# Row scores in groups of four 128x128 blocks, a third of them without a seed, and a written order of steps

## The edit

The three groups of a unit become: the diagonal block of token tile 0 of four heads, the full block below it (tile 1 against keys 0 to 127) of four heads, and the diagonal block of tile 1 of four heads. The full blocks have no masked entry, so ScalarE seeds only groups 0 and 2, and TensorE writes group 1 with start=True on its first matmul. All row matmuls are 128 columns wide. The third group's maxima go to a tile of their own, `mx_own`; after each sixth reduction VectorE joins them with the second group's, and GpSimd waits for that join. The sorted ticks give way to a list that is written out in full, in which the steps of all kinds stand in a new order.

```diff
-ATTENTION = {
-    ("seed", 0): (-36, -37, -23, -31), ("rmax", 0): (-25, 9, -17, -16), ("row", 0): (-12, -16, -9, -12),
...
+TURNS = """
+bias ln_stats*2 ln_apply weights ln_apply xt weights xt proj.0.0.0.0123 proj.0.1.0.01 weights*2 proj.0.1.0.2
+weights proj.0.1.0.3 weights proj.0.0.1.0123 proj.0.1.1.0123 qkt.0.1.0 qkt.0.0.0 qkt.0.0.1 qkt.0.1.1
+proj.0.1.3.0123 proj.0.0.3.012 stack.0.0 stack.0.1 stack.0.2 stack.0.3 ln_stats*2 proj.0.1.2.012 weights
+proj.0.1.2.3 proj.0.0.3.3 proj.0.0.2.012 ln_apply*2 proj.0.0.2.3 xt*2 ln_stats*2 weights proj.1.0.1.01 stack.0.4
+proj.1.1.2.0 seed row*2 rmax seed gate_a rmax stack.0.5 proj.1.1.1.01 row rmax seed proj.1.0.1.23 row rmax row
...
+wo.3.1.0123
+"""
...
+    kinds["seed"] = [(n,) for n in range(3 * NB * NU) if n % 3 != 1]
...
-        row_seed = sb("row_seed", [P, 2, 512], BF16)
+        row_seed = sb("row_seed", [P, 512], BF16)
...
                 if kind == "msplit":
...
-                    pool.wait_ge(row_max, 6 * (s + 1))
+                    pool.wait_ge(max_joined, s + 1)
...
                     n = step[1]
                     if n == 0:
-                        act.wait_ge(row_seed_ready, 2)
-                    if n < 2:
+                        act.wait_ge(row_seed_ready, 1)
                         act.wait_ge(row_opened, 1)
-                    else:
+                    if n >= 2:
                         act.wait_ge(row_max, n - 1)
-                    nc.scalar.activation(row_bank[n % 2][:, :], row_seed[:, 0 if n % 3 == 0 else 1, :],
-                                         ACT.Copy).then_inc(row_seeded, 1)
+                    nc.scalar.activation(row_bank[n % 2][:, :], row_seed[:, :], ACT.Copy).then_inc(row_seeded, 1)
...
-                    t, h0, h1 = (0, o, o + 4) if i == 0 else (1, o + 2 * i - 2, o + 2 * i)
                     dve.wait_ge(row_full, n_ + 1)
-                    dve.tensor_reduce(m[:, h0:h1, t], row_bank[n_ % 2][:, :].rearrange("p (h n) -> p h n", h=h1 - h0),
+                    dve.tensor_reduce(mx_own[:, U // 2 % 2, o:o + 4] if i == 2 else m[:, o:o + 4, i],
+                                      row_bank[n_ % 2][:, :].rearrange("p (h n) -> p h n", h=4),
                                       AX.X, ALU.max).then_inc(row_max, 1)
+                    if n_ % 6 == 5:
+
+                        dve.wait_ge(row_max, n_ + 1)
+                        dve.tensor_tensor(m[:, :, 1], m[:, :, 1], mx_own[:, U // 2 % 2, :],
+                                          ALU.max).then_inc(max_joined, 1)
...
                     pe.wait_ge(stack_in[u], 96 * (b + 1))
-                    pe.wait_ge(row_seeded, n + 1)
-                    heads = range(4) if i == 0 else range(2 * i - 2, 2 * i)
-                    t = 0 if i == 0 else 1
-                    bank = row_bank[n % 2][:, :].rearrange("p (h n) -> p h n", h=len(heads))
-                    width = 512 // len(heads)
-                    for j, h in enumerate(heads):
-                        last = pe.matmul(bank[:, j, :], stack[0:96, 0, 4 * u + h, t * P:(t + 1) * P],
-                                         stack[0:96, 1, 4 * u + h, 0:width], start=False, stop=True,
-                                         skip_group_check=True)
+                    if i != 1:
+                        pe.wait_ge(row_seeded, n - (n + 1) // 3 + 1)
+                    elif n >= 2:
+
+                        pe.wait_ge(row_max, n - 1)
+                    t, kb = ((0, 0), (1, 0), (1, 1))[i]
+                    for h in range(4):
+                        last = pe.matmul(row_bank[n % 2][:, h * P:(h + 1) * P],
+                                         stack[0:96, 0, 4 * u + h, t * P:(t + 1) * P],
+                                         stack[0:96, 1, 4 * u + h, kb * P:(kb + 1) * P],
+                                         start=(i == 1 and h == 0), stop=True, skip_group_check=True)
                     last.then_inc(row_full, 1)
```

More of the change, by code:

```diff
@@ L33 @@
 MASK = -66504.0
-ATTENTION = {
-    ("seed", 0): (-36, -37, -23, -31), ("rmax", 0): (-25, 9, -17, -16), ("row", 0): (-12, -16, -9, -12),
[L40 to L44, removed]
[4 rows of a table removed]
-}
@@ L53 @@
[L53 to L89, removed]
@@ L92, in plan @@
-def plan(NB, NU):
[L99 to L105, removed]
-            else:
[L107 to L129, removed]
@@ new lines @@
+rmax proj.1.1.1.23 proj.1.1.2.12 seed*2 row rmax proj.1.1.2.3 proj.1.0.0.0 row msplit rmax row rmax seed
+proj.1.0.0.12 gate_b proj.1.0.0.3 mt seed row rmax proj.1.1.3.01 experts proj.1.1.3.23 row rmax seed
+proj.1.0.2.01 tt*2 row rmax seed proj.1.0.2.23 gmt row rmax proj.1.0.3.0 ln_apply proj.1.0.3.12 row*2 rmax
+msplit rmax stack.0.7 tt proj.1.0.3.3 seed*2 tt ln_apply xt mt tt proj.1.1.0.0 stack.0.6 row rmax row rmax seed
+tt proj.1.1.0.123 xt tt row tt rmax row rmax msplit qkt.1.0.0 seed pv qkt.1.1.1 ov qkt.1.1.0 qkt.1.0.1 tt*2 row
@@ new lines @@
+rmax proj.2.1.0.012 mt proj.2.1.0.3 seed tt*2 proj.2.0.0.0 row*2 proj.2.0.0.1 rmax proj.2.0.0.2 rmax ln_stats
+seed tt*2 row rmax row rmax proj.2.0.0.3 seed delta seed tt row rmax delta tt msplit stack.1.0 row proj.2.1.1.0
+row pv rmax*2 seed*2 ov row mt proj.2.0.1.0 stack.1.1 row rmax*2 row tt*2 seed ln_apply proj.2.1.1.12
+proj.2.0.1.1 row stack.1.2 rmax seed gate_a tt stack.1.3 tt row rmax*2 msplit seed proj.2.1.1.3 tt*2 pv tt*2 ov
+gate_b mt row rmax seed proj.2.0.1.23 row ln_stats rmax pv ov stack.1.5 row rmax proj.2.1.3.0 seed proj.2.1.3.1
@@ new lines @@
+stack.1.4 proj.2.1.3.23 tt*2 gmt otok.0.1.0 otok.0.1.1 row tt row rmax*2 msplit proj.2.1.2.012 seed proj.2.1.2.3
+ctxt.0.0.1 tt*2 row rmax otok.0.0.0 ln_apply row rmax mt proj.2.0.2.01 seed*2 proj.2.0.2.23 otok.0.0.1
+ctxt.0.0.0 tt row*2 tt rmax*2 stack.1.7 qkt.2.0.1 qkt.2.1.1 proj.2.0.3.01 seed proj.2.0.3.23 qkt.2.1.0 row*2
+qkt.2.0.0 rmax*2 msplit tt*2 stack.1.6 stack.2.0 seed wo.0.0.012 stack.2.2 wo.0.0.3 ctxt.0.1.0 tt row*2 rmax*2
+xt*2 stack.2.1 seed*2 pv tt row*2 mt rmax*2 ctxt.0.1.1 tt seed proj.3.0.0.0 proj.3.0.1.0 ov proj.3.0.1.1 row
@@ new lines @@
+stack.2.3 rmax row tt*2 seed proj.3.0.0.12 rmax msplit proj.3.0.1.2 tt stack.2.4 tt row rmax row rmax seed
+proj.3.0.1.3 proj.3.0.0.3 seed mt pv tt row tt ov stack.2.5 row rmax*2 seed wo.0.1.01 tt*2 gate_a row*2 wo.0.1.2
+rmax*2 msplit wo.0.1.3 seed row rmax row tt rmax seed tt pv seed row tt rmax otok.1.0.0 ov tt row stack.2.7 row
+rmax seed rmax proj.3.1.0.012 row gate_b seed rmax msplit mt row rmax proj.3.1.1.01 proj.3.1.0.3 proj.3.1.1.2
+seed row rmax seed tt*2 row rmax proj.3.1.1.3 mt pv tt stack.2.6 row tt rmax row rmax qkt.3.1.0 qkt.3.0.1
@@ new lines @@
+proj.3.1.3.01 seed*2 proj.3.1.3.23 tt qkt.3.1.1 row*2 qkt.3.0.0 stack.3.0 tt*2 stack.3.1 proj.3.0.2.012 rmax*2
+msplit ov proj.3.0.2.3 proj.3.1.2.0123 seed row rmax tt*2 stack.3.2 seed otok.1.1.0 row rmax delta*2 tt mt row
+pv rmax seed row rmax ctxt.1.0.0 seed tt*2 otok.1.1.1 otok.1.0.1 ov row*2 rmax*2 msplit proj.3.0.3.0 stack.3.3
+tt ctxt.1.0.1 tt seed proj.3.0.3.123 tt*2 row rmax row rmax seed pv ov row mt rmax row wo.1.0.01 rmax seed*2
+tt*2 row rmax msplit wo.1.0.2 row rmax tt*2 seed gmt stack.3.4 stack.3.5 row rmax seed wo.1.0.3 ctxt.1.1.0 tt
@@ new lines @@
+row tt rmax row mt rmax seed pv row rmax ctxt.1.1.1 tt seed tt row otok.2.0.0 ov wo.1.1.0 rmax stack.3.6
+wo.1.1.1 row rmax msplit tt*2 seed row stack.3.7 rmax seed wo.1.1.23 mt row*2 rmax*2 tt*2 seed pv ov row rmax
+tt*2 seed row rmax otok.2.1.0 otok.2.1.1 tt delta row msplit row tt*2 rmax*2 ctxt.2.0.0 pv seed*2 tt otok.2.0.1
+row rmax mt ctxt.2.0.1 tt*2 row wo.2.0.012 rmax seed tt row*2 rmax*2 msplit tt ov wo.2.0.3 ctxt.2.1.1 tt*2
+ctxt.2.1.0 pv mt gate_a tt gate_b ov tt delta wo.2.1.012 tt*2 wo.2.1.3 gmt tt*2 pv tt*2 ov otok.3.0.0 delta*2
@@ new lines @@
+otok.3.0.1 pv ov ctxt.3.0.0 otok.3.1.0 ctxt.3.1.0 otok.3.1.1 ctxt.3.0.1 wo.3.0.012 ctxt.3.1.1 wo.3.0.3
+wo.3.1.0123
+"""
+def plan(NB, NU):
+    kinds = {
+        "weights": [(0, i) for i in range(8)], "bias": [(0,)], "experts": [(0,)],
+    }
+    for kind in ("ln_stats", "ln_apply", "xt", "delta"):
+        kinds[kind] = [(b, t) for b in range(NB) for t in range(2)]
+    for kind in ("row", "rmax", "tt"):
+        kinds[kind] = [(n,) for n in range(3 * NB * NU)]
+    kinds["seed"] = [(n,) for n in range(3 * NB * NU) if n % 3 != 1]
+    for kind in ("msplit", "mt", "pv", "ov"):
+        kinds[kind] = [(s,) for s in range(NB * NU // 2)]
+    for kind in ("gate_a", "gate_b", "gmt"):
+        kinds[kind] = [(b,) for b in range(NB)]
+    in_turn = {kind: iter(args) for kind, args in kinds.items()}
+    order = []
+    for word in TURNS.split():
+        word, _, times = word.partition("*")
+        kind, *args = word.split(".")
+        if kind in in_turn:
+            order += [(kind,) + next(in_turn[kind]) for _ in range(int(times or 1))]
+        elif kind in ("proj", "wo"):
+            order += [(kind,) + tuple(int(i) for i in args[:-1]) + (int(k),) for k in args[-1]]
+        else:
+            order.append((kind,) + tuple(int(i) for i in args))
```

(7 more changed lines are left out.)

## What the kernel has to compute

```python
xn = layernorm(x)
q, k, v = split(xn @ qkv_w + qkv_b)           # per head; q and k then rotated (rope)
scores = q @ k.T * scale + (1 - causal) * -66504.0
ctx = softmax(scores) @ v
s = ctx @ out_w + out_b
gates = softmax over the top 2 of 4 router logits (xn @ router_w.T)
g = silu(sum_e gates_e * (xn @ A_e.T @ B_e.T) * LORA_SCALE)
return x + s * g
```

## The kernel as it stood

| | |
|---|---|
| time, median of 3 runs | 251.03 us (250.29 to 253.16) |
| profiled execution, own time | 252.79 us |
| its span | 251.0 us |
| granted TensorE clock, mean | 0.97 |
| TensorE (PE) busy | 220.1 us, 88% |
| VectorE (DVE) busy | 172.5 us, 69% |
| ScalarE (ACT) busy | 147.7 us, 59% |
| GpSimd (POOL) busy | 128.3 us, 51% |

### One profiled run, no edit

How to read it: one execution, slowest core, us unless ns; L and a number is a source line. 1 busy time by engine, 2 the same in 40 slices (tenths; PEclk the granted TensorE clock), 3 DMA queues, 4 the chain that set the end, 5 groups by cost and what they waited for, 6 DMA issues and landing times.

```text
span 251.0 us, 5362 instructions
## 1 busy us (share of the span) xinstructions
PE 220.1 (88%) x1792; PEld 164.4 (65%) x1792; DVE 172.5 (69%) x362; ACT 147.7 (59%) x294; POOL 128.3 (51%) x239
## 2 busy tenths in 40 slices
PE   7779699869686889999999999999999879978992
PEld 7657587645464567888668778786596446645671
DVE  6677953765498975668999656689985785851451
ACT  2560331548465974367978543589795898764420
POOL 7258873426275544636666445564664451654212
PEclk9999999999977999999999999999999999979798
DMA  7895015555403545530035455400345555011002
GB/s 241 280 406 198 3 29 104 100 100 102 75 4 63 102 85 103 95 67 4 2 71 101 86 133 124 85 3 2 68 89 96 124 134 95 2 46 44 3 0 84
DMA packets 15672, 22.29 MB, mean 89 GB/s; under 512 B 5150, under 2 KB 5150, under 8 KB 15646
## 3 DMA queue, kind: packets, MB, share of 16 engines
q1 hardware_dynamic: 14686, 21.75, 37.9%
q10 hardware_dynamic: 960, 0.21, 0.4%
HBM read 7.00 MB, written 2.10 MB: 36 GB/s over the span
## 4 chain that ended last, share of the span: by engine, by line
PE 45%; DVE 15%; SPq 13%; ACT 8%; issue 7%; POOL 7%; DMA 4%; POOLq 1%; ACTq 0%; DVEq 0%
SPq L371 12%; PE o_bank L871 8%; PE misc_bank L763 7%; PE misc_bank L764 6%; PE misc_bank L765 6%; PE t_bank L847 5%; PE row_bank L821 5%; DVE mx L686 4%; ACT probs L540 4%; ACT row_bank L528 2%; DVE part_rest L673 2%; POOL w_lo L427 2%; DMA stack<-in_w_all 2%; DVE parts L676 2%; PE misc_bank L880 2%
## 5 line engine op out<-in xcount | busy, mean ns | idle before, releaser
L686 DVE TENSOR_REDUCE mx<-row_bank 128x2 f32<-128x512 f32 (+1 forms) x96 | 64.4, 685 | 24.6 <-PE row_bank L821 24.2
L528 ACT ACTIVATE row_bank<-row_seed 128x512 f32<-128x512 bf16 x96 | 57.0, 607 | 25.5 <-DVE mx L686 25.2
L461 POOL TENSOR_SCALAR_AFFINE_SELECT probs<-probs 128x256 f32<-128x256 f32 (+1 forms) x96 | 45.1, 487 | 34.6 <-ACT probs L540 33.4
L540 ACT ACTIVATE probs<-t_bank 128x512 f32<-128x512 f32 x96 | 53.8, 602 | 1.4 <-PE t_bank L847 1.0
L763 PE MATMUL misc_bank<-w_hi,x_hi 128*128 128x512 f32 (+2 forms) x128 | 48.0, 375 | 3.6 <-issue 1.6
L821 PE MATMUL row_bank<-stack 96*128 96x128 bf16 (+1 forms) x256 | 36.8, 248 | 12.1 <-ACT row_bank L528 8.9
L764 PE MATMUL misc_bank<-w_lo,x_hi 128*128 128x512 f32 (+2 forms) x128 | 44.4, 347 | 0.0
L765 PE MATMUL misc_bank<-w_hi,x_lo 128*128 128x512 f32 (+2 forms) x128 | 44.4, 347 | 0.0
L847 PE MATMUL t_bank<-stack 99*128 99x256 bf16 (+1 forms) x256 | 33.9, 249 | 3.0 <-ACT probs L540 1.1
L821 PEld LDWEIGHTS row_bank<-stack 96*128 96x128 bf16 x256 | 16.7, 98 | 26.4 <-issue 22.3
L763 PEld LDWEIGHTS misc_bank<-w_hi,x_hi 128*128 128x128 f32 x128 | 24.2, 189 | 7.7 <-DVE rope_sin_part L640 2.1
(11 more groups left out here) (105 smaller groups left out, 339.2 us busy)
## 6 DMA issues: line engine op xcount, KB each, us to landing
stack<-parts SPq DMA_DIRECT2D x192, 64.0 KB, 2.3
stack<-in_w_all SPq DMA_DIRECT2D x4, 512.0 KB, 5.2
out<-fin SPq DMA_DIRECT2D x8, 256.0 KB, 2.2
xs<-in_x SPq DMA_DIRECT2D x3, 512.0 KB, 9.9
stack<-in_w_all SPq DMA_DIRECT2D x2, 580.0 KB, 6.8
probs<-in_w_out SPq DMA_DIRECT2D x2, 512.0 KB, 9.0
xs<-in_x SPq DMA_DIRECT2D x2, 256.0 KB, 2.8
v_bias<-in_bias SPq DMA_DIRECT2D x1, 256.0 KB, 3.4
```

What stands on the lines that cost most here:

```text
L461: pool.affine_select(out=own, in_=own, compare_op=ALU.is_ge, fill=0.0, base=0, pattern=[[0, heads], [1, P]], channel_multiplier=-1).then_i ...
L528: nc.scalar.activation(row_bank[n % 2][:, :], row_seed[:, 0 if n % 3 == 0 else 1, :], ACT.Copy).then_inc(row_seeded, 1)
L540: nc.scalar.activation(probs[:, n % NPR, :], t_bank[n % 2][:, :], ACT.Exp, scale=SCALE).then_inc(exp_done, 1)
L686: dve.tensor_reduce(m[:, h0:h1, t], row_bank[n_ % 2][:, :].rearrange("p (h n) -> p h n", h=h1 - h0), AX.X, ALU.max).then_inc(row_max, 1)
```

## Timing with the edit

New time over old: 0.948, so faster.

| | before | after |
|---|---|---|
| median | 252.09 us (4 runs) | 239.19 us (4 runs) |
| ratio, 95% interval | | 0.948 (0.935 to 0.961) |
| the same kernels, measured again | 253.20 us (23 runs) | 240.15 us (6 runs) |
| ratio, 95% interval | | 0.946 (0.941 to 0.951) |
| profiled execution, own time / span | 252.79 / 251.0 us | 236.71 / 235.0 us |

The account below looks back on a forecast made before the run. TensorE was taken to bound the kernel where the change acts, with ScalarE and TensorE waiting for each other near the end. Savings of 3.0, 1.5 and 1 us sum to about 5.5 us: 251.0 to 245.5 us, range 238 to 253 us.

Parts of the forecast that it names:

- The written order: List of steps for all engines: starts the row scores earlier, so stretches before 100 us fill better; counted as 1 us.
- the thin stretches before 100 us: Part of the timeline before 100 us that should fill better through the written order; counted as 1 us.
- The earlier start of the row scores: In the written order, row scores start some nine projection steps earlier, filling the stretches before 100 us better; 1 us.
- The dropped seeds: ScalarE loses 32 of 96 seeds, 19 us; 3.0 us from TensorE's waits and 1.5 us near the end counted.
- the 1.5 us near the end: Where ScalarE is nearly full, 3 us of seed time is freed for the exponentials; 1.5 us of it counted.
- The narrow matmuls at no cost: On TensorE, two 256-column matmuls become four of 128, each form 0.38 us; 128 added matmuls cost next to nothing.
- The joins: 16 tiny VectorE steps, each waiting for the reduction before it; estimated 0.2 us each, 3 us on an engine with slack.
- The way to the slower side: A TensorE or VectorE step queued ahead of missing data delays all later ones; about 256 us, chance of slower 0.15.

## Looking back

### Why the prediction was right, and which of its terms was mis-sized

The prediction was 245.5 us, 2.2% less than before, and faster with a chance of 0.68. The kernel became 5.4% faster (240.15 us against 253.20 us, ratio 0.946, interval 0.941 to 0.951): inside the range, with more than twice the forecast gain of 2.2%, and mostly for a term that had been counted least.

- **The written order, counted as 1 us of 5.5, is the main cause.** The kernel before with only the order exchanged, all 96 seeds kept, took 242.52 us against 253.81 us: ratio 0.953 (0.948 to 0.959), some 12 us of 253. This is the step that failed. The prediction looked at the thin stretches before 100 us and priced them by an earlier start of the row scores, nine projection steps, instead of by what TensorE lacked there: from 40 to 90 us it was busy for 39.2 of 50 us at a granted clock of 0.93. With only the order exchanged it was busy for 44.3 us at 0.97, and after the whole change for 46.5 at 0.98, with 42 projection steps in place of 28. The room of 10.8 idle us was in the profile of before. The second half of the order was not priced at all and gives some 5 us: from the 48th of 96 exponentials to the end, the new groups took 95.8 us in the old order and 90.7 and 90.9 us in the new one, in one trace of the old order and two of the new.
- **The earlier start of the row scores** is worth at most some 4 us by itself: with the old order up to the first row scores and the new one behind them the kernel took 244.23 us, ratio 0.962 (0.955 to 0.969) for 0.946. The place where the two orders were joined has its own price in that time, so it isn't shown that the start alone is worth more than the 1 us it was given.
- **The dropped seeds, counted as 4.5 us, depend on the order.** The forecast was 3.0 us as one third of TensorE's 8.9 us of waits for seeds, and 1.5 us as time freed for the exponentials near the end. In the old order 1.1 us of the waits went and no time: the new groups alone took 253.99 us against 253.81 us, ratio 1.001 (0.997 to 1.005). In the new order the same seeds are worth 1.6%, some 4 us: with zeros seeded into the full blocks the changed kernel stood at 0.962 (0.955 to 0.969), and TensorE waited 9.2 us for seeds, for 3.7 us without them. That 4.5 us comes near this is in part luck: a third of the waits was to go, and 1.1 of 8.9 us went in the old order, 5.5 of 9.2 us in the new; no run measured the 1.5 us near the end by itself. Why the old order kept its waits is open. The place of a seed in the list is not enough to explain it: before, a seed stands 6.8 steps behind the reduction that frees its bank, in the mean, and with only the order exchanged 3.1 steps, yet TensorE waited 9.6 us for seeds there, and no run moved a single seed.
- **The narrow matmuls at no cost: held** in the matmuls themselves. They were busy for 36.2 us against 36.8 us for the old groups, both in the new order with all seeds. Narrow blocks and joins together stood at 0.962 against 0.953 for the old groups, an estimated 2 us, but the intervals overlap. The joins were estimated at 0.2 us each and took 168 ns.
- **The way to the slower side did not happen in the change, but is real.** The prediction gave about 256 us should a step on TensorE or VectorE be queued ahead of data that isn't there. When the two orders were joined in the middle, projections and the router's step stood ahead of the reductions of the row scores. The scores were in their banks at 161.45 us, VectorE began to reduce them at 164.66 us, the seeds could come only behind that, and TensorE stood idle for 4.67 us. The kernel took 255.92 us (ratio 1.009), although it ended in the better order. The rule of the Trainium skill, "PSUM — Partial Sum Buffer", section "Engine vs sequencer instructions", is that the queues of ScalarE, VectorE and GpSimd are strictly first in, first out; the trace agrees: the reductions, whose scores had been ready for 3.2 us, began only when the rotation and the router's instructions that stand ahead of them in the list were done.
- **Left open:** how much the granted clock gave by itself. Its mean rose from 0.97 to 0.99 between the two profiles, but over the repeated runs its median was 0.972 before (23 runs) and 0.977 after (6 runs). The share of the clock not granted is then worth 7.1 us of 253 before and 5.5 us of 240 after, so an estimated 1.5 us of the 13 came by the clock. It follows from how TensorE is kept busy, and no run changed it alone. Nor was it tried which single moves within the order matter.

### What to carry to other kernels

Where in-order engines walk one list, price the list first: take the stretches where the bounding engine is not full, count its idle time and its lost clock, and ask what independent work could be brought forward into them. Taking work off an engine with slack can bring nothing until the order lets others use the slots: here 19 us of seeds bought nothing in the old order and about 4 us in the new. To value part of an order by splicing two lists, read the time between fixed milestones in the traces, since a joint can cost as much as the part gives.

### What was not expected of the hardware

With the two orders joined in the middle, a gap of 4.67 us in TensorE's work was followed by projection passes at 0.43 us start to start, where 0.24 us had been the pace before the gap: the lower of the two clocks, 1.2 for 2.4 GHz. The granted clock was 0.50 from 166 to 170 us and 0.64 from 170 to 175 us, though TensorE was busy for all of those 5 us, and 1.00 from 175 to 180 us. So the gap cost more than its own length. The Trainium skill, "TensorE: Matmul & The Clock Gate", section "Wait — 56ns, not 53.3ns?", gives 426.7 ns and 215.7 ns for back-to-back matmuls of 512 columns at the two clocks; the trace agrees with the first and shows 0.23 to 0.24 us for the second.

The clock also fell without so long a gap: before the change the engine was busy for 7.5 and 7.6 of 10 us from 50 to 70 us, with no idle stretch above 1.79 us, and the granted clock was 0.94 from 60 to 70 us and 0.84 in the 10 us after that.
